# First block: step rows before all products; last block: scores and outer products in other banks

**Profiler page.** One profiled execution on the slowest core, in us unless ns is written; L12 is line 12 of the kernel. 1 busy time (PEld: TensorE's weight loads), 2 busy tenths in 40 slices (PEclk: granted clock), 3 DMA queues, 4 the chain that ended last, 5 costly groups with the idle time before them and its releaser, 6 DMA issues.

```text
span 1040.8 us, 38876 instructions
## 1 busy us (share of the span) xinstructions
PE 727.8 (70%) x16816; PEld 550.4 (53%) x16816; DVE 837.9 (81%) x1710; ACT 447.6 (43%) x613; POOL 330.8 (32%) x501
## 2 busy tenths in 40 slices
PE   2367838857778768865977677776887598635488
PEld 2345626645556645654755555564565476524466
DVE  3634997899888996899789888999689979996631
ACT  2265525526363527343553626352734355330132
POOL 2000033353326134323335332613442324433700
PEclk9998878988789869897988878986979698865579
DMA  5021301210022102110121002200211011010001
GB/s 183 20 83 47 88 0 44 70 44 27 24 69 66 28 2 89 46 44 7 43 64 51 26 24 69 66 28 2 89 46 44 7 43 43 3 29 3 4 3 41
DMA packets 19112, 44.52 MB, mean 43 GB/s; under 512 B 3072, under 2 KB 9360, under 8 KB 18800
## 3 DMA queue, kind: packets, MB, share of 16 engines
q1 hardware_dynamic: 18928, 41.82, 13.0%
HBM read 39.13 MB, written 2.49 MB: 40 GB/s over the span
## 4 chain that ended last, share of the span: by engine, by line
DVE 34%; PE 30%; issue 20%; ACT 8%; POOL 2%; DVEq 0%; ACTq 0%; POOLq 0%
PE ps L441 10%; DVE ZS L1107 7%; DVE ps L1147 6%; DVE rec_t L1103 4%; PE ps L538 3%; ACT pd L767 3%; DVE rt L1124 3%; DVE AB L1147 2%; PE ps L457 2%; DVE E L1188 2%; PE ps L518 2%; PE ps L477 2%; PE ps L379 1%; PE ps L740 1%; PE ps L552 1%
## 5 line engine op out<-in xcount | busy, mean ns | idle before, releaser
L441 PE MATMUL ps<-V,w_ring 128*128 128x256 f32 x1024 | 281.4, 427 | 20.3 <-issue 15.5
L441 PEld LDWEIGHTS ps<-V,w_ring 128*128 128x128 f32 x1024 | 208.8, 213 | 68.4 <-issue 30.1
L813 ACT ACTIVATE sq<-ps 128x512 f32<-128x512 f32 x128 | 76.3, 596 | 164.0 <-PE ps L441 163.9
L1107 DVE TENSOR_TENSOR ZS<-ZS,rec_t 128x128 f32<-128x128 f32 x512 | 142.5, 318 | 0.6
L1103 DVE TENSOR_TENSOR rec_t<-AB,ZS 128x128 f32<-128x128 f32 x512 | 141.7, 318 | 0.5
L971 POOL TENSOR_TENSOR C<-AB,raw 128x1024 f32<-128x1024 f32 x32 | 75.5, 2382 | 167.7 <-DVE AB L1147 167.7
L538 PE MATMUL ps<-C,raw 32*32 32x32 f32 x8192 | 93.4, 199 | 33.1 <-issue 26.6
L477 PE MATMUL ps<-rt,sel 96*128 96x256 bf16 x256 | 49.8, 337 | 93.3 <-DVE raw L1147 58.0
L538 PEld LDWEIGHTS ps<-C,raw 32*32 32x32 f32 x8192 | 83.4, 110 | 53.9 <-issue 53.7
L457 PE MATMUL ps<-sq,band 128*32 128x256 f32 x512 | 72.8, 408 | 34.4 <-ACT sq L813 34.4
L819 ACT ACTIVATE raw<-ps 128x512 f32<-128x512 f32 x128 | 75.8, 592 | 29.8 <-PE ps L538 29.8
(11 more groups left out here) (158 smaller groups left out, 1339.8 us busy)
## 6 DMA issues: line engine op xcount, KB each, us to landing
w_ring<-in_w_bc SPq DMA_DIRECT2D x64, 512.0 KB, 3.6
x_scratch<-raw SPq DMA_DIRECT2D x1, 1024.0 KB, 3.9
xt<-in_x SPq DMA_DIRECT2D x8, 128.0 KB, 2.1
out_y<-C SPq DMA_DIRECT2D x4, 256.0 KB, 2.3
x<-x_scratch SPq DMA_DIRECT2D x7, 128.0 KB, 3.3
coef<-in_sel SPq DMA_DIRECT2D x1, 512.0 KB, 5.1
w_conv<-in_conv_w SPq DMA_DIRECT2D x1, 512.0 KB, 4.4
w_ring<-in_w SPq DMA_DIRECT2D x2, 256.0 KB, 2.8
```

What stands on the lines that cost most here:

```text
L441: mm = pe.matmul(ps[:, 6 + u % 2, TB * i:TB * i + TB], weights[:, half, P * g4:P * g4 + P], V[:, half, :], start=(half == 0), stop=(half = ...
L813: act.activation(sq[:, u % 3, :], ps[:, 6 + u % 2, :], ACT.Square).then_inc(sq_ready, 1)
L1107: dve.tensor_tensor(two_ways(ZS, *new, r), two_ways(ZS, *old, r), rec_t[:, gh], op).then_inc(rec_a, 1)
```

**Timings so far.**

| what | us |
|---|---|
| median of 3 runs (lowest, highest) | 1050.32 (1047.83, 1053.66) |
| the profiled execution: its time, its span | 1042.56, 1040.8 |
| busy in the span: TensorE, VectorE, ScalarE, GpSimd | 727.8, 837.9, 447.6, 330.8 |
| first block: one `d_rows` half on TensorE, its copy on ScalarE | 1.99, 1.93 |
| first block: scan on VectorE, start and duration | 63.18, 4.56 |
| first block: turned copy, Ln, Exp on ScalarE; one table load | 4.02, 1.96, 3.81; 1.28 |
| one sum of squares (8 matmuls) at the full clock | 1.06 |
| first block: coefficients on VectorE from start to the recursion | 92.32 to 102.49 |
| last block: mask of the second half of the scores | 986.93 to 988.15 |
| last block: spreading the last four states on ScalarE | 2.58 |
| last block: state outputs 4 to 7 end; projection ends | 999.86; 1005.68 |

**Task.**

```python
# mixer, xn = layernorm(x)
gate, value_raw, params = split(xn @ W_in.T)
value = silu(causal_conv4(value_raw) + dw_bias)
dt = clip(softplus(params[..., 0] + dt_bias), 1e-4, 0.1); kd = 0.5 * sigmoid(params[..., 1])
bc = value @ W_bc.T                       # per head: Bz, Bx, Cz, Cx, each normalized over 32 states
S = 1 / (1 + dt * kd + dt * dt * A)
z = S * (z - dt * A * s + dt * Bz * u)    # step over time
s = s + dt * z + dt * Bx * u
y = Cz . z + Cx . s
x = x + ((y + skip * value) * silu(gate)) @ W_out.T
# feed-forward, x2 = layernorm(x), even and odd of tokens 1..16
m1, m2 = outer(even[:4], odd[:4]), outer(even[4:], odd[4:])   # reshaped to (512,128), (128,512)
out = x + gelu(x2 @ (W1 + scale * m1).T + b1) @ (W2 + scale * m2).T + b2
```

**Change tried.** In the first block the decay rows are computed ahead of the convolution of the values, which goes to bank 5 instead of 7, and `dt_rows` ahead of all products. ScalarE does the turned copy, Ln and Exp before it evicts any product. In the last block the masked second half of the scores goes to banks 6 and 7 instead of 0 and 1, the 14 early tiles are turned ahead of the local outputs, and the outer products (now in banks 6 and 7) stand between the two halves of the state outputs. VectorE adds the outer products to the weights before it gates, and copies the turned tiles and adds the bias later.

```diff
--- before.py
+++ after.py
@@ -371,12 +371,12 @@
 
         @block.tensor
         def _(pe):
-            def value(b):
+            def value(b, bank=7):
 
                 pe.wait_ge(raw_ready, 16 * b)
                 for half in range(2):
                     for tap in range(KC):
-                        mm = pe.matmul(ps[:, 7, TB * half:TB * half + TB], w_conv[:, tap, P * half:P * half + P],
+                        mm = pe.matmul(ps[:, bank, TB * half:TB * half + TB], w_conv[:, tap, P * half:P * half + P],
                                        xn_flat[:, CH * tap:][:, bass.ds(b * (HALO + TB), TB)],
                                        start=(tap == 0), stop=(tap == KC - 1))
                 mm.then_inc(val_mm, 1)
@@ -394,8 +394,9 @@
 
                 if gh == 1:
                     pe.wait_ge(x4_ready, 16 * b + 16)
-                    pe.wait_ge(gate_ready, b)
-                    pe.wait_ge(v_ready, 2 * b + 2)
+                    if not isinstance(b, int) or b:
+                        pe.wait_ge(gate_ready, b)
+                        pe.wait_ge(v_ready, 2 * b + 2)
                 else:
                     pe.wait_ge(d_out, 2 * b + 1)
                 for g4 in range(4):
@@ -525,13 +526,16 @@
                     pe.wait_ge(ec, EC * b + EH * gh + EH)
                     pe.wait_ge(ec_pool, EP * b + 4 * gh + 4)
                     pe.wait_ge(kin_ready, 2 * b + gh + 1)
-                    if gh == 1 and not (isinstance(b, int) and b + 1 == NB):
+                    if gh == 1 and isinstance(b, int) and b + 1 == NB:
+                        pe.wait_ge(gate_ready, NB)
+                    elif gh == 1:
                         pe.wait_ge(coef_used, 10 * b + 20)
                 elif part == 2 and gh == 0:
                     pe.wait_ge(gm_ready, 3 * b + 1)
                 pe.sem_inc(begun, 1)
                 for k in range(8 * part, 8 * part + 8):
-                    gc, bank = HG * gh + k, 5 if gh == 0 else k // 16
+                    last = isinstance(b, int) and b + 1 == NB
+                    gc, bank = HG * gh + k, 5 if gh == 0 else 6 * last + k // 16
                     for comp in range(2):
                         for j in range(4):
                             rows = slice(32 * j, 32 * j + 32)
@@ -676,29 +680,29 @@
             def outer_products():
 
                 pe.wait_ge(lt_moved, 16)
-                pe.wait_ge(copied2, 2)
+                pe.wait_ge(gm_ready, 3 * NB)
 
                 def token(t):
                     return lt[0:1, (t - 1) * DM:t * DM]
                 for r in range(4):
-                    pe.matmul(ps[:, 0, DM * r:DM * r + DM], token(2 + 2 * r), token(1 + 2 * r), start=True, stop=True)
+                    pe.matmul(ps[:, 6, DM * r:DM * r + DM], token(2 + 2 * r), token(1 + 2 * r), start=True, stop=True)
                 for r in range(4):
-                    out = ps[:, 1, :].rearrange("p (q o) -> p q o", q=4)[:, :, 32 * r:32 * r + 32]
+                    out = ps[:, 7, :].rearrange("p (q o) -> p q o", q=4)[:, :, 32 * r:32 * r + 32]
                     mm = pe.matmul(out, token(10 + 2 * r), token(9 + 2 * r).rearrange("o (k q) -> o q k", q=4),
                                    start=True, stop=True)
                 mm.then_inc(outer, 1)
 
             pe.wait_ge(zeroed, 14)
             pe.wait_ge(w_loaded, 16 * NREST)
-            value(0)
             d_rows(0, 1)
+            value(0, 5)
             d_rows(0, 0)
+            dt_rows(0)
             for u in range(8):
                 product(0, 0, u)
                 if u >= 2 and u % 2 == 0:
                     sums(0, 0, u // 2 - 1)
             sums(0, 0, 3)
-            dt_rows(0)
             first_half(0, False)
             second_half(0, False, True)
             with pe.Fori(1, NB - 1) as b:
@@ -711,11 +715,11 @@
             inputs_moved(last, 1)
             for part in range(4):
                 scores(last, 1, part)
+            turn_tiles(0, EARLY)
             outputs_local(last)
-            turn_tiles(0, EARLY)
             outputs_state(last, 0)
+            outer_products()
             outputs_state(last, 4)
-            outer_products()
             projection(last)
 
 
@@ -752,13 +756,16 @@
 
         @block.scalar
         def _(act):
+            def d_copy(b, gh):
+                act.wait_ge(d_mm, 2 * b + 2 - gh)
+                if gh == 1:
+                    act.wait_ge(rec_a, REC * b)
+                act.activation(d_rows_of[:, HG * gh:HG * gh + HG, 1:].rearrange("p (g c) l -> p g l c", c=CH),
+                               over_time(psf[:, 3072:4096]), ACT.Copy).then_inc(d_out, 1)
+
             def d_copies(b):
-                for i, gh in enumerate((1, 0)):
-                    act.wait_ge(d_mm, 2 * b + i + 1)
-                    if i == 0:
-                        act.wait_ge(rec_a, REC * b)
-                    act.activation(d_rows_of[:, HG * gh:HG * gh + HG, 1:].rearrange("p (g c) l -> p g l c", c=CH),
-                                   over_time(psf[:, 3072:4096]), ACT.Copy).then_inc(d_out, 1)
+                d_copy(b, 1)
+                d_copy(b, 0)
 
             def products_turned(b):
                 act.wait_ge(pd_ready, b + 1)
@@ -776,13 +783,13 @@
                 act.activation(pi[:, :, :].rearrange("p l a -> p a l"), d_rows_of, ACT.Exp,
                                scale=-1.0).then_inc(pi_ready, 1)
 
-            def value(b):
+            def value(b, bank=7):
                 act.wait_ge(val_mm, b + 1)
                 if not isinstance(b, int) or b:
                     act.wait_ge(dtv_used, b)
                     act.wait_ge(sv_ready, 2 * b)
                 for half in range(2):
-                    act.activation(V[:, half, :], ps[:, 7, TB * half:TB * half + TB], ACT.Silu,
+                    act.activation(V[:, half, :], ps[:, bank, TB * half:TB * half + TB], ACT.Silu,
                                    bias=conv_b[:, half:half + 1]).then_inc(v_ready, 1)
 
             def gate(b):
@@ -882,6 +889,9 @@
                 if before:
                     spread_states(b - 1, 4)
                 rows_out(b, 1, 7, 8)
+                if not before:
+                    act.wait_ge(ub_zero, 1)
+                    act.wait_ge(vb_ready, 1)
                 own_values(b)
                 split_scales(b, 0)
                 roots(b, 1)
@@ -906,8 +916,6 @@
                 rows_out(b, 0, 6, 8)
                 roots(b, 0)
 
-            act.wait_ge(ub_zero, 1)
-            act.wait_ge(vb_ready, 1)
             act.wait_ge(pro, 2 * TT + 1)
             act.activation(ln_rstd[:, :], ln_mv[:, :, 1], ACT.Sqrt).then_inc(pro_act, 1)
             for k in range(4):
@@ -923,11 +931,15 @@
             act.wait_ge(pro_pe, TT + 2)
             for k in range(4):
                 act.activation(xT4[:, 512 * k:512 * k + 512], ps[:, k, :], ACT.Copy).then_inc(pro_act, 1)
-            value(0)
             act.wait_ge(zeroed, 14)
-            d_copies(0)
+            d_copy(0, 1)
+            value(0, 5)
+            d_copy(0, 0)
             act.wait_ge(x4_stored, 64)
-            next_block(0)
+            products_turned(0)
+            inverse_products(0)
+            rows_out(0, 0, 0, 8)
+            roots(0, 0)
             first_half(0, False)
             second_half(0, True)
             with act.Fori(1, NB - 1) as b:
@@ -1190,7 +1202,7 @@
             def mask_scores(b, part):
 
                 dve.wait_ge(g_mm, 3 * b + part + 1)
-                gm, scored = (GM[0][:, 16 * part:16 * part + 16], ps[:, 5, :]) if part < 2 else (GM[1], slot(0))
+                gm, scored = (GM[0][:, 16 * part:16 * part + 16], ps[:, 5, :]) if part < 2 else (GM[1], psf[:, 3072:4096] if isinstance(b, int) and b + 1 == NB else slot(0))
                 dve.tensor_tensor(gm, scored.rearrange("p (a l) -> p a l", l=L),
                                   causal[:, :].unsqueeze(1).broadcast_to([P, gm.shape[1], L]), ALU.mult).then_inc(gm_ready, 1)
 
@@ -1351,22 +1363,21 @@
             dve.wait_ge(x1_ready, NB)
             layernorm(0, EARLY, 0, 0)
             mask_scores(NB - 1, 2)
-            for f in range(FG - 1):
-                copy_turned(f)
-            bias(0, EARLY)
+            copy_turned(0)
+            dve.wait_ge(outer, 1)
+            dve.scalar_tensor_tensor(out=w1, in0=ps[:, 6, :], scalar=scale, in1=w1, op0=ALU.mult,
+                                     op1=ALU.add).then_inc(ffn_ready, 1)
+            dve.scalar_tensor_tensor(out=w2, in0=ps[:, 7, :].rearrange("p (b o) -> p b o", b=4), scalar=scale,
+                                     in1=w2, op0=ALU.mult, op1=ALU.add).then_inc(ffn_ready, 1)
             gated(NB - 1)
-
-
-            dve.wait_ge(outer, 1)
-            dve.scalar_tensor_tensor(out=w1, in0=ps[:, 0, :], scalar=scale, in1=w1, op0=ALU.mult,
-                                     op1=ALU.add).then_inc(ffn_ready, 1)
-            dve.scalar_tensor_tensor(out=w2, in0=ps[:, 1, :].rearrange("p (b o) -> p b o", b=4), scalar=scale,
```

(6 more changed lines are left out.)

**After the run.** New time over old: 0.988, so faster.

| | median us | lowest to highest | ratio to before, 95% interval |
|---|---|---|---|
| before, first comparison | 1049.07 | 1046.63 to 1053.66 | |
| changed, first comparison | 1037.49 | 1032.74 to 1041.95 | 0.988, 0.9837 to 0.9923 |
| before, second comparison | 1046.85 | 1039.35 to 1057.16 | |
| changed, second comparison | 1038.56 | 1036.55 to 1353.41 | 0.9918, 0.9886 to 0.9949 |

By the ratios the change makes the kernel 8.6 us (second comparison: 0.0082 x 1046.85) to 12.6 us (first: 0.012 x 1049.07) faster, about 1%; the medians differ by 8.3 and 11.6 us. Three executions fell into a slower state and are left out of the ratios: the changed kernel once at 1353.41 us and the changed last block alone once at 1350.42 us, both at a granted clock of 1.0, and before once at 1057.16 us.

The account below looks back on a forecast made before the run. TensorE was taken to bound the first block, through the inner step sizes, and everything after the last projection. First block 0.6 plus last block 3.1 gave 3.7 us (0.35%) less: 1046.6 us, between 1042.0 and 1050.5.

Parts of the forecast that it names:

- The values are turned at about 105 instead of 105.7 us; of 17 us some 0.6 are kept: First block: recursion could start 17 us earlier but stops at its third step for inner step sizes; 0.6 us gained.
- 25 us from the restart to the inner step sizes: First block: TensorE's remaining products and sums take about 22 us, plus 3 us for restarting at half clock after idling.
- Last block: Last block: mask hidden 1.3, outer products 2.6, gating bare minus 1.4, half clock ending sooner 0.6; 3.1 us gained.
- The bias that was moved: Last block: the bias, moved behind the last layernorm, runs beside TensorE's products and costs nothing.
- The rival on the other side: First block: half clock lasts some 20 us instead of 6, products cost 10 us, not 3; about 1054 us; slower 0.08.

Follow-up runs that it names:

- second comparison: The whole change, unaltered, measured again beside the kernel before on one chip: ratio 0.9918 (0.9886 to 0.9949), 8.6 us less.

**Why the prediction was wrong.**

The forecast was 1046.6 us, with 1042.0 to 1050.5 as the range and 3.7 us as the gain. The kernel takes 1037.5 to 1038.6 us and gained 8.6 to 12.6 us.

**Main cause.** The forecast was subtracted from a trace in which the old first block happened to be fast; in four of the five profiled executions of the old order it is slower, and the new order is fast in all of its four. From the turning of the step sizes to the turning of the values, three traces of before took 61.2, 68.3 and 69.4 us (mean 66.3), three of the changed kernel 61.6, 60.9 and 59.5 (60.7): 5.6 us. The reordered first block alone gained 4.3 us (ratio 0.9959, 0.9935 to 0.9982).

What makes the old order slow is TensorE's granted clock. In four of the five traces of that order without spare work it fell to 0.5 (1.2 instead of 2.4 GHz) in parts of the convolution, the second half of the decay rows and the first products. Those four took 68.2 to 69.4 us; the fifth had the full clock there and took 61.2. Of the 7.1 us between the first and the second trace of before, 2.6 arise ahead of the scan (convolution 5.41 instead of 3.72 us, second half of the decay rows 3.03 instead of 1.99). Another 2.9 arise between the end of the scan and ScalarE's turned copy, which used to stand behind the evictions of three products (4.8 us instead of 1.9), and 1.5 behind it. In the new order the copy follows the scan after 0.1 us in every trace, and the stretch is short although the first half of the decay rows ran in part at half clock (3.75, 3.12 and 2.70 us). With no part of the change, spare products went with full clock from 48 to 76 us and brought the stretch to 60.1 us in their one trace. The kernel with them was 11.5 us faster (ratio 0.989, 0.9847 to 0.9932), but that time holds a shorter loop too, 9.5 us of it in the trace, and is no measure of what the clock costs here.

**"The values are turned at about 105 instead of 105.7 us; of 17 us some 0.6 are kept": the step that failed.** This is the term for the reordered first block, 0.6 us, and it measured 5.6 us in the traces and 4.3 us alone. Its arithmetic for the new order was close: it gave TensorE 25 us from the restart to the inner step sizes, and TensorE took 25.1. The values are turned at 103.0 us, 2.7 us earlier, and the stretch before them starts 3.1 us earlier, so that the order alone gives nothing against that one trace. What was wrong is the 105.7 us it was taken from. That trace had TensorE at full clock in the decay rows and first products; two further ones of the same kernel turned the values at 111.9 and 112.8 us. The prediction brought the half clock in as a risk of the new order (10 us more) and never asked what it did to the old one. There was a sign ahead of the result: the profiled execution took 1042.56 us beside a median of 1050.32.

**What the prediction put at nothing.** The diff also takes two waits for GpSimd's fills from ScalarE's start. The first square root starts 6 us earlier; the turned step sizes start at 41.9 instead of 43.8 us (means of three traces each), 1.9 us. Alone this part measured 1.5 us, which noise covers (ratio 0.9986, 0.9957 to 1.0014). The other 4 us are lost at once: one of VectorE's layernorm scalings lasts 4.1 to 4.9 us instead of 0.33 in all four traces with the early square root. In the first trace of the changed kernel it starts at 12.5 us, beside a GpSimd product that runs from 12.18 to 14.5 and fills that end at 16.9. The Trainium skill, "SBUF — State Buffer", section "Who interferes with whom", states that a tensor_scalar on VectorE can take the port pair that it shares with GpSimd, and that the one that comes second blocks fully. The trace agrees in that the scaling starts second and takes 4509 ns; it outlasts the product by 2.5 us, and no run moved GpSimd's work away, so the cause is not shown.

**Last block: right.** Forecast 3.1 us, with mask and outer products hidden and gating bare. The new last block alone gained 3.8 us (ratio 0.9964, 0.9931 to 0.9997, which is 0.3 to 7.2 us). From the last block's turned values to the end, three traces each give 160.5 before and 157.9 changed, 2.6 us. The projection does wait 1.61 us for gating, and the outer products shrank from 3.9 to 3.0 us, in part in a stretch of full clock. The bias that was moved cost nothing that the traces show.

**The rival on the other side** (half clock for 20 us after the pause, 1054 us) did not come: TensorE restarted at half clock, and the first product took 3.78 us, but from 80 to 84 us on the clock was full in the three traces of the changed kernel.

**The sum.** By the means of three traces: start 1.9, first block 5.6, last block 2.6 us, 10.1 together; the 772 to 778 us between differ by 1.6 us, which is within their own scatter of 4.5 to 5.1. Measured are 8.6 and 12.6 us. Still open: which piece of the first block's order gains how much. Scalar order and step-size rows alone, with the decay rows left behind the values, measured only 1.2 us (ratio 0.9989, 0.9964 to 1.0014). Its one trace had the full clock and 61.8 us for the stretch, against 61.2 in the full-clock trace of before. An estimate from the traces gives that order 64.4 us at half clock: 21.3 us to the scan as in the second trace of before, 4.7 for the scan and 38.4 behind it as in its own trace. That would be 3.9 us less than the 68.3 of before, more than was measured; why is not known. What the decay rows add would then lie ahead of the scan, which starts 21.3 and 22.4 us after the turned step sizes in the two half-clock traces of before and 17.5 to 18.1 us in the changed kernel; this was not tested. How often an execution that was not profiled has the half clock in the first block is not known either.

**What to carry to other kernels.**

Before a trace is used as the base of a sum, compare its own time with the median: one that is 7.8 us below it is a favourable execution, and what it lacks may be just what the change removes. A second trace of the same kernel would have shown it. Where a chain on another engine passes through TensorE's results, price it at both clock levels, for the old order as well as the new; here the new order gained 0.5 us against the full-clock trace and 8.1 us against the mean of the two others. And list every wait that a diff moves, those at the very start too.

**What the runs showed of the hardware.**

- Ten unused products in idle stretches made the kernel 11.5 us faster, more than the whole change at its second measurement (8.6). In the one trace 9.5 us of it show between the first block and the last (765.6 us against a mean of 775.2 in three traces of before), well behind the spare work: there VectorE has none of the waits for TensorE's state outputs and projection that come to 8.4 to 13.0 us in the ten other traces. The cause is open.
- The same code of the first block took 61.2 us in one trace, with a granted clock of 1.00 from 44 to 72 us, and 68.2 to 69.4 us in four, with 0.50 in parts of that stretch. The Trainium skill, "TensorE: Matmul & The Clock Gate", section "HAM oscillation — how this bites in real kernels", describes a TensorE that falls back to half clock in each wait for a transfer between short bursts of matmuls. The second trace of before is of that kind, with waits for ScalarE in place of transfers: its clock is 0.50 from 64 to 68 us, between the decay rows and the products. The first trace does not agree: with the same waits of about 2 us around the decay rows its clock stayed at 1.00.
- The traces part earlier than that. In four of the ten traces without spare work the 32 matmuls with the input weights in the prologue take 6.93 us, and the clock stays at 1.00 through the 14.4 us that TensorE then idles. In the other six they take 3.68 to 4.17 us, and the clock falls to 0.50 within the pause of 16.3 to 16.7 us. The first trace of before is of the first kind, the second and third are of the second:
```profile
23.14 6.93 PE L660 MATMUL ps<-w_in,xn_pad 128*128 128x64 f32 x32
```
```profile
23.25 3.68 PE L660 MATMUL ps<-w_in,xn_pad 128*128 128x64 f32 x32
```
  What decides between the two was not tested, and it does not decide all that follows: one trace of the changed kernel and the one of its reordered first block alone are of the first kind, and their clock still fell to 0.50 between 50 and 56 us.
- One VectorE scaling of 128x128 that takes 0.33 us otherwise lasted 4.1 to 4.9 us beside GpSimd's product and fills, in all four traces in which the two met.
